# Spreading the second list's exchanges over seven halves, with its search in the last two steps

**Trace summary.** One profiled execution on the slowest core, in us unless ns is written; L12 is line 12 of the kernel. 1 busy time (PEld: TensorE's weight loads), 2 busy tenths in 40 slices (PEclk: granted clock), 3 DMA queues, 4 the chain that ended last, 5 costly groups with the idle time before them and its releaser, 6 DMA issues.

```text
span 3174.2 us, 21963 instructions
## 1 busy us (share of the span) xinstructions
PE 998.8 (31%) x4867; PEld 673.4 (21%) x4867; DVE 2165.9 (68%) x4009; ACT 775.1 (24%) x1568; POOL 1291.0 (41%) x1234
## 2 busy tenths in 40 slices
PE   6777784996111009465644100000000000000000
PEld 3444552664111006344423100000000000000000
DVE  6999889999999489978688563653243431421788
ACT  4555443443111004143322100000000000000344
POOL 0000000000000477777000077777777777763760
PEclk8777666998555559778967655555555555555555
DMA  2223239911000213223100212114121111104567
GB/s 65 70 76 77 68 106 390 150 69 63 0 0 0 22 25 79 58 52 58 65 31 30 45 18 24 26 17 32 18 22 18 22 18 22 18 7 101 146 207 233
DMA packets 259507, 202.36 MB, mean 64 GB/s; under 512 B 101592, under 2 KB 207445, under 8 KB 258902
## 3 DMA queue, kind: packets, MB, share of 16 engines
q1 hardware_dynamic: 189766, 114.21, 14.3%
q0 software_dynamic: 46336, 44.61, 8.9%
q10 hardware_dynamic: 23314, 42.60, 4.1%
HBM read 94.51 MB, written 107.07 MB: 64 GB/s over the span
## 4 chain that ended last, share of the span: by engine, by line
POOL 27%; DVE 25%; PE 16%; DVEq 12%; issue 11%; DMA 4%; ACT 3%; ACTq 1%; SPq 0%; POOLq 0%
POOL sb_rows_g L768 25%; PE bank L1008 5%; DVE sb_xi L1661 5%; DVE sb_xi L1654 5%; PE bank L998 5%; DVEq L1670 4%; DVE sb_inv L1359 2%; PE bank L924 2%; DVE sb_hid_y L1494 2%; DVEq L1390 1%; PE bank L987 1%; DVEq L1380 1%; DVE sb_y_new L2145 1%; DVE sb_stats L1332 1%; DVE sb_new L1882 1%
## 5 line engine op out<-in xcount | busy, mean ns | idle before, releaser
L768 POOL DMA_INDIRECT sb_rows_g<-scr_node,sb_srcs x1024 | 1085.6, 1060 | 312.1 <-issue 312.1
L1661 DVE TENSOR_TENSOR sb_xi<-sb_xi 128x512 f32<-128x512 f32 (+2 forms) x852 | 427.1, 568 | 67.1 <-ACT sb_xi L1157 53.4
L768 POOL DMA_INDIRECT sb_hid_y<-scr_level,sb_row_at x8 | 8.2, 1027 | 815.8 <-DVE sb_row_at L1418 813.9
L1909 DVE TENSOR_TENSOR sb_score<-sb_rows_g,sb_df 128x256 f32<-128x256 f32 x16 | 10.9, 681 | 470.7 <-DMA sb_rows_g<-scr_node,sb_srcs 470.4
L998 PE MATMUL bank<-sb_tnT_in,sb_w 128*128 128x512 f32 x512 | 239.6, 622 | 95.6 <-ACT sb_xi L1162 42.9
L1654 DVE TENSOR_TENSOR sb_xi<-sb_xi 128x1024 f32<-128x1024 f32 (+2 forms) x258 | 243.5, 944 | 28.1 <-ACT sb_xi L1162 11.3
L1008 PE MATMUL bank<-sb_w,sb_hid_y 128*128 128x128 f32 x2048 | 262.6, 282 | 0.0
L1008 PEld LDWEIGHTS bank<-sb_w,sb_hid_y 128*128 128x128 f32 x2048 | 238.3, 192 | 29.0 <-issue 29.0
L1655 DVE TENSOR_TENSOR sb_xi<-sb_xi 128x1024 f32<-128x1024 f32 (+2 forms) x258 | 243.9, 945 | 0.0
L1180 ACT ACTIVATE sb_hid_y<-bank,sb_b1c 128x512 f32<-128x512 f32 x256 | 164.1, 690 | 240.3 <-PE bank L998 238.4
L1203 ACT ACTIVATE sb_keep<-sb_drop 128x1280 f32<-128x1280 f32 x16 | 20.3, 1269 | 811.6 <-DVE sb_drop L1936 811.5
(11 more groups left out here) (335 smaller groups left out, 1916.4 us busy)
## 6 DMA issues: line engine op xcount, KB each, us to landing
scr_expert_out<-sb_y_new ACTq DMA_DIRECT2D x64, 512.0 KB, 3.8
sb_y_in<-scr_expert_out SPq DMA_DIRECT2D x32, 1024.0 KB, 6.8
scr_state<-sb_zeros POOLq DMA_DIRECT2D x6, 4096.0 KB, 53.9
sb_rows_g<-scr_node,sb_srcs POOLq DMA_INDIRECT x1024, 2.4
scr_state<-sb_state SPq DMA_DIRECT2D x16, 768.0 KB, 3.3
scr_tnT<-sb_tnT SPq DMA_DIRECT2D x34, 256.0 KB, 2.0
sb_tnT_in<-scr_tnT ACTq DMA_DIRECT2D x34, 256.0 KB, 2.7
sb_xa<-in_x SPq DMA_DIRECT2D x64, 128.0 KB, 2.6
```

The lines of the kernel that those rows point to most:

```text
L768: pool.indirect_dma_start(to, None, table, bass.IndirectOffsetOnAxis(ap=index, axis=0), **kw).then_inc(s, 16)
L1661: last = dve.tensor_tensor(vb[:, :, d, :, c], va[:, :, d, :, 0], va[:, :, d, :, 1], ALU.min if c == d else ALU.max)
```

**Starting point.**

| | before |
|---|---|
| median of 3 runs | 3184.3 us (3178.92 to 3187.57) |
| profiled execution, its own time | 3176.0 us |
| its span on the core | 3174.2 us |
| DVE busy | 2165.9 us (68%) |
| POOL busy | 1291.0 us (41%) |
| PE busy | 998.8 us (31%) |
| ACT busy | 775.1 us (24%) |

**Task.**

```python
h = (x_flat @ W_gat).reshape(M, HEADS, NUM_EXPERTS)
e = leaky_relu(a_src[src] + a_dst[dst], 0.2)
e_max = segment_max(e, dst);  ee = exp(e - e_max[dst])
alpha = ee / (segment_sum(ee, dst)[dst] + 1e-16)
agg = segment_sum(h[src] * alpha[:, :, None], dst) + b_gat
scores = layernorm(agg).reshape(M, HEADS, NUM_EXPERTS).mean(1)
w, chosen = softmax over the top 2 of scores
out = sum over experts ei of g_ei * (gelu(x @ W1[ei] + b1[ei]) @ W2[ei] + b2[ei])
```

**Modification.** Three constants and two places in SP's stream are changed.

- `SORTED_BY`: two exchanges in each half from (0,1) to (3,1), instead of 4, 5 and 5 in three halves.
- The search of list 1 stands in the halves of the last two steps, (-2,0) to (-1,1), instead of (2,0) to (3,1). The constants are read by DVE, POOL, ACT and SP, so all four move their parts.
- `EXPERT_CHUNKS`: 14 chunks ahead of all exchanges, 4 behind exchange 13 and the search of list 0, and one behind each of the exchanges 14 to 27.
- On SP, the store of list 1's keys comes in (3,1) instead of (1,1); the store of the own terms, and the read of the number of trips, come ahead of the wait for the half's state instead of behind the half's stores; and in a half u = 1 the tails and flags are issued ahead of the store of the state instead of behind it.

```diff
@@ -62,8 +62,8 @@
 NEAR = 16
 WORDS = NEAR * HEADS
 PARTS = 2 + EXPERTS
-SORTED_BY = {(0, 1): 4, (1, 0): 9, (1, 1): 14}
-BLOCKS_AT, RANK2_AT, RANK3_AT, OWN_AT = (2, 0), (2, 1), (3, 0), (3, 1)
+SORTED_BY = {(0, 1): 2, (1, 0): 4, (1, 1): 6, (2, 0): 8, (2, 1): 10, (3, 0): 12, (3, 1): 14}
+BLOCKS_AT, RANK2_AT, RANK3_AT, OWN_AT = (-2, 0), (-2, 1), (-1, 0), (-1, 1)
 MAX_PAIRS = COLS // (4 * T)
 ROUTES = 4
 SCALED = 2
@@ -78,7 +78,7 @@
 ROUNDS = -(-EDGES // WIN) + 1
 KEYS_FROM = CHUNKS // 2 + 6
 EXCHANGES = 2 * (LOG_E - LOG_C)
-EXPERT_CHUNKS = {-1: 13, 13: 7, 15: 2, 17: 2, 19: 2, 21: 2, 23: 2, 25: 1, 27: 1}
+EXPERT_CHUNKS = {-1: 14, 13: 4, **{n: 1 for n in range(14, 28)}}
 SKIP = float(1 << 20)
 TR, FA = True, False
 
@@ -645,12 +645,19 @@
                         load_keys(k + 2, b)
                     if some(k):
                         carries(k - 1, 1 - b)
+                if (j, u) == OWN_AT:
+                    sp.wait_ge(own_made, 1)
+                    put(own_d[0:M].rearrange("(d j) f -> j d f", j=P), node[:, :, :], own_stored)
+                    sp.wait_ge(trips_ready, 1)
+                    put_back.append(sp.value_load(trips_i[0:1, 0:1], min_val=1, max_val=EDGES))
                 sp.wait_ge(state_ready, 2 * k + u + 1)
-                put(at_step(state_steps, k)[:, u * T:(u + 1) * T], state[:, u], state_out[u])
-                if u == 1:
+                if u == 0:
+                    put(at_step(state_steps, k)[:, 0:T], state[:, 0], state_out[0])
+                else:
                     with nc.allow_non_contiguous_dma(reason="one number per run"):
                         put(tails_d, state[:, 1, T - 1], tails_stored)
                         put(flags_d.unsqueeze(1), run_now[:, 2:3], tails_stored)
+                        put(at_step(state_steps, k)[:, T:2 * T], state[:, 1], state_out[1])
                         sp.wait_ge(tails_stored, 32 * (k + 1))
                         put(tails[:, :, :], tails_d.rearrange("p (h j) -> h p j", j=PARTS), tails_loaded)
                         put(whole[:, :], flags_d.partition_broadcast(HEADS), tails_loaded)
@@ -663,7 +670,7 @@
                 put(cprev[:, b], chain_d, cprev_loaded)
 
             def second_list(j, u):
-                if (j, u) == (1, 1):
+                if (j, u) == (3, 1):
                     store_keys(1)
                 with nc.allow_non_contiguous_dma(reason="one number per partition"):
                     if (j, u) == RANK2_AT:
@@ -676,12 +683,6 @@
                         sp.wait_ge(widths_stored, 48)
                         sp.wait_ge(rounds_ready, 2)
                         put(widths[:, :, 0], trips_d.unsqueeze(0), widths_in)
-                if (j, u) == OWN_AT:
-                    sp.wait_ge(own_made, 1)
-                    put(own_d[0:M].rearrange("(d j) f -> j d f", j=P), node[:, :, :], own_stored)
-                    sp.wait_ge(trips_ready, 1)
-                    trips = sp.value_load(trips_i[0:1, 0:1], min_val=1, max_val=EDGES)
-                    put_back.append(trips)
 
             put_back = []
 
```

**Effect.** Change in run time: -4.1%.

The changed kernel takes 3054.7 us in the median (3045.1 to 3070.5), the kernel before 3185.9 in the same comparison: ratio 0.9594, 95% interval 0.9549 to 0.9640, that is 131 us less where 123 were forecast. The profiled execution took 3056.9 us, its span 3055.1; against the profiled one of before that is 119.1 us less.

A forecast was written before the change was run, and what follows sets the result against it. Bound: POOL's unbroken gathers, starting when DVE's work lets POOL go on behind the hole. Last gather at 1975.3 + 722.9 + 21.3 = 2719.5 instead of 2842.4, 122.9 us gained; 3184.3 - 122.9 = 3061, range 3040 to 3085 (0.75).

The forecast's parts named there:

- The hole and what ends it: POOL's gap in edge work: row_at wait of 230.7 us goes, some 165 us wait for `mend(0)` stays, (3,0) 140 us earlier.
- A pair: Two second-list exchanges on DVE, one chunk behind each: 2.1 + 24.7 + 28.2 = 55.0 us.
- The first list's extra chunk: Fourteenth expert chunk ahead of the first exchange: not hidden, moves all that follows by 16.9 us.
- Steps 3 to 7: POOL's later gathers: (3,0) with (3,1) 183.4 us, then 722.9 as before plus 21.3 for the moved search.
- the margin at `mend(1)`: End of (3,1): DVE is there at 1970.5, POOL at 1974.0, so no wait, 3.5 us to spare.
- The tail: Kernel's end behind the last gather: 332 us, unchanged.
- SP's edits at nothing: Reordered SP stores and the search in the last two steps, covered by DVE's idle: between -8 and +5 us, taken as 0.
- (a): Rival: first chunks as warm as the second, half the fourteenth chunk hidden: about 3042 us; chance 0.07.
- (c): Rival: lone chunks stay at PE's lower clock, 32.6 us each, 15.5 more a pair: 3166 us; chance 0.06.
- (d): Rival: lone chunks cost 37.9 us, 20.8 more a pair; POOL waits longer for `mend`: 3203 us; chance 0.04 with (e).
- (b): Rival: DVE late into (7,1), end uncovered beyond 20.5 us of lateness; 60 us would give 3101; chance 0.08.
- (e): Rival: POOL waits elsewhere in steps 2 and 3, a wait the hole covered; chance 0.04 together with (d).

The follow-up runs named there:

- after: The changed kernel, with the whole change against the kernel before: 3054.7 us, and 3057.9 us when measured once more.
- e9_tails_old: The changed kernel with only SP's order of state store, tails and flags put back as before, own's store staying early: 3057.1 us, ratio 0.9598.

**Why the prediction was right, step by step.**

**The hole and what ends it: right.** No wait for row_at, one wait for fixo of 158 us (165 forecast), (2,1) at once, no wait at `mend(1)`. That DVE's clock sets the end of the hole is shown from three sides: more on that clock came out at the end of the kernel (two chunks behind even exchanges, +110), less of it too (two behind odd ones, -47, of which 15 are the fourteenth chunk's), and so did `mend` made earlier on the same clock (-53).

**A pair: right.** From even to odd exchange 24.4 us in the mean of the seven (23.6 to 25.1), forecast 24.7; the odd one's sorting 27.8, forecast 28.2. One reading beside the sum was off by a slice: the second list's exchanges of before begin at 1362 us, so the 17th slice holds none of them, and they run on through slices at 0.6 and 0.7. No term rests on it. From the scans' end of (0,0), 1387.3, to POOL's scatter it is 407.1 us, forecast 413.3.

**The first list's extra chunk: right, 1 us too small.** Idle at the first exchange 20.3 against 2.4 in the earlier trace rows: 17.9, forecast 16.9; undone, 17.6 in the profile and 15 in the median.

**Steps 3 to 7: right.** (3,0) with (3,1) took 186.0 (183.4), the margin at `mend(1)` was 9 us (3.5), and (4,0) to the last scatter 739.8 (722.9 + 21.3 = 744.2). The tail is 333.2 (332). The search at the end is covered, with 27.9 and 23.0 us of idle left.

**The sum of the profile.** Against 122.9: +6.2 from pairs and scans, +4.4 from the halves of the end, -2.6 at (3,0) and (3,1), -1.0 for the chunk, -1.4 for the tail, and -9.1 because DVE stood ready for the first exchange at 774.6 instead of 765.4. That gives 119.4; the profiles show 119.1. The last term is not in the prediction, and its cause is open (last section): it stands already at the end of the convolution, 526.0 against 516.8 us, ahead of the first expert chunk. Without it the profiles' gain is 128; the medians' is 124 to 131. That the forecast came so near is partly luck: its misses of +10.6 and -14.1 us nearly cancel.

**SP's edits at nothing: right for the change as it is, but a term was not priced.** The cover named for own's store (it goes out before DVE's idle, POOL wants it behind the last gather) is there, 26 us of it. It depends on the new order: in the last half the order of before costs 27 us, where in (3,1) of before the store went out at 2146 and POOL had no wait for it. The text named a price for DVE coming late into the last half, but none for this store without its cover. The up to 8 us that earlier tails might have brought are nothing.

**The rivals.** (a) did not come: the first chunks were not as warm as the second (their first products took 8.6 to 10.1 us, not 7.0), and none of the fourteenth chunk was hidden. (c) and (d) needed chunks of 32.6 and 37.9 us; they took 18.5 to 20.0, so PE's clock rose inside each. The mechanism of (d) is real, though: with 16.9 us more a pair POOL did wait at `mend(1)`, and the kernel was 0.7% from no gain. With seven pairs and the margin of 9 us, the 124 to 131 us would have been gone at 19 to 20 a pair (an estimate); the text said 18.1. (b) did not come in any run with own's store early. (e) would have shown as waits in steps 2 and 3 other than the one for fixo, and there are none.

The stretches of the changed kernel with the pairs, by engine (us, busy us and instructions of PE, PEld, DVE, ACT, POOL, then the granted clock, DMA share, GB/s):

```profile
1380.00:1560.00 180.00, 82.53 (x400) 55.27 (x400) 129.83 (x208) 58.62 (x88) 141.29 (x128) 0.73 0.25 48
...
1740.00:1920.00 180.00, 83.21 (x401) 55.85 (x402) 146.12 (x264) 59.97 (x95) 99.06 (x88) 0.74 0.23 50
```

The granted clock is 0.73 to 0.74 with lone chunks. The Trainium skill's page TensorE: Matmul & The Clock Gate, section "HAM oscillation — how this bites in real kernels", describes short bursts that each start cold. The trace agrees on the start (8.6 to 10.1 us for the first products, 7.0 in a warm chunk of the earlier trace rows). The place of the burst counts far more here: with bursts of two chunks in both, the place behind the odd exchange gave 3011 and the place behind the even one 3167, and only 15 of these 156 us are the fourteenth chunk's.

**What to carry to other kernels.**

When a queue stands in a wait that another engine's later work will end, write down that engine's clock up to the releasing step and ask of each piece on it whether it must stand in front; here a pair of exchanges moved behind `mend` brought 53 us, and chunks moved beside the longer sorting 32 (42 in the profile). Put filler work where the engine that sets the clock is busy longest, and not evenly. When a step is moved to the end of a kernel, its stores lose their cover first: price each with the order that it had.

**What the runs showed of the hardware.**

**The stretch ahead of the lists differs between profiles.** Its code is the same in all thirteen kernels, but DVE stands ready for the first exchange between 765.4 us (before) and 798.0 (only the tails' order as before), 33 us apart. That last profile took 3075.8 us where the median of its kernel is 3057.1. The eight profiles with fourteen chunks first lie at 774.6 to 798.0, the five with thirteen at 765.4 to 779.8. The fourteenth chunk runs only behind this stretch, and taking it away brought 15 us in the median, no more than its own 17.6; whether it has a part in the difference is not shown. The granted clock in four stretches of 100 us of it (us, PE busy and instructions, granted clock, DMA share, GB/s), first of the kernel with the search moved alone, ready at 769.8:

```profile
100.00:200.00 100.00, 74.31 (x372) 0.74 0.23 74
200.00:300.00 100.00, 80.42 (x345) 0.65 0.22 69
300.00:400.00 100.00, 73.49 (x364) 0.76 0.31 76
400.00:500.00 100.00, 75.44 (x375) 0.76 0.40 142
```

and of the kernel with the chunks alone, ready at 788.8:

```profile
100.00:200.00 100.00, 78.23 (x338) 0.64 0.21 66
200.00:300.00 100.00, 77.90 (x349) 0.67 0.23 71
300.00:400.00 100.00, 79.42 (x340) 0.64 0.29 71
400.00:500.00 100.00, 78.61 (x340) 0.64 0.29 100
```

Of the 52 such stretches in the thirteen profiles, 44 run either at 0.64 to 0.67 with 329 to 354 matmuls recorded, or at 0.74 to 0.76 with 364 to 378. The three profiles with four low ones are the three latest, from 788.8 us on. What makes a stretch go the one way or the other is open. It is why a difference of some 15 us between two profiles says little here, and why distances from the first exchange were compared instead.

**A small store is slow, and a large one queued behind it waits.** In (3,1) of after the flags' store of 0.5 KB, issued at 2003.9 us, lands 9.3 us later, and the state's store of 768 KB, issued behind it at 2004.4, lands after 10.6; the state of (3,0), with nothing small ahead of it, took 3.3. In the same half with the order of before (`e9_tails_old`) the state takes 3.3 and the flags behind it 8.5. So the flags are slow in either order, and only the state's time changes. DVE waits for both in a row, 14.7 us in after and 14.4 with the old order, so the order is worth nothing here.
